# Landmark columns copied at register offsets instead of gathered by products, in a fused token-mixing, landmark-attention and expert network layer

## The diff under test

With 16 slots, TensorE no longer multiplies with `gather`; ScalarE and VectorE make the high and low parts of the 384 token columns, and then VectorE copies 16 columns (high and low parts, both halves: 128x4 elements each) of `XT` to its columns T + k, from offsets that it holds in 16 registers. The registers are read from a small row in four pieces during the first turns. The key projection waits for these copies. The part of the product `h` that adds x is computed earlier on TensorE, just ahead of `z`. The copies of the transposed values move from VectorE to ScalarE, before the step that takes `xt`; `split_x` moves behind `take_v`, and the low part of x moves from late in VectorE's turn to before the clamps of `cq`. At the start, sample 0 of x is loaded in the table block, the tables go on the queue of ScalarE ahead of the weights, the 16 loads of the value bias go to a later turn, the token weights are rounded before the attention weights, and the weights of the output phase are loaded one turn later and split two turns later.

```diff
@@ landmark_tables
-        weights_loads += [(a["bvz"][h % hpc * slots:(h % hpc + 1) * slots, h // hpc, 0:DA],
-                           ins["bv"][:, h * DA:(h + 1) * DA].broadcast_to([slots, DA])) for h in range(HA)]
...
         def _(sy):
-            for dst, src in loads:
-                sy.dma_start(dst, src).then_inc(loaded, 16)
             for dst, src in token_loads:
                 sy.dma_start(dst, src).then_inc(token_weights, 16)
+            for half in (slice(0, C), slice(C, P)):
+                sy.dma_start(a["x"][half, 0, :, :].rearrange("p l h -> p (l h)"),
+                             ins["x"][0:1].rearrange("n c l -> c (n l)")).then_inc(t.semaphore("a_x_loaded0"), 16)
...
         def _(act):
+            for dst, src in loads:
+                act.dma_start(dst, src).then_inc(loaded, 16)
             for dst, src in weights_loads:
                 act.dma_start(dst, src).then_inc(weights, 16)
...
+            if slots == SMALL:
+                link(ve.tensor_copy(t.rows[:, :], t.banks[1][0:1, 0:slots]))
...
+            if slots == SMALL:
+                mm = pe.matmul(t.banks[1][0:1, 0:slots], token[:, :], pick[:, 0:slots], start=True, stop=True)
...
@@ systems_phase
+        H_AHEAD = ("z", 0) if slots == SMALL else ("h", 0)
+        xl_made = Signal(sem("xl_made"), slots)
+        XW = T if slots == SMALL else TL
+        def take_turned(eng):
+            def step(x):
+                for i in range(NT * TB):
+                    eng.wait_ge(ready["t"].sem, ready["t"].upto(x, i))
...
+                    copy = eng.activation(dst, src, ACT.Copy) if slots == SMALL else eng.tensor_copy(dst, src)
+                    copy.then_inc(free["t"].sem, 1)
+            return step
...
-                pipeline(sy, [(3, load_txt), (7, store_z), (0, load_x), (0, load_weights), (4, store_h), (6, store_w),
+                pipeline(sy, [(3, load_txt), (7, store_z), (0, load_x), (1, load_weights), (1, load_value_bias), (4, store_h), (6, store_w),
...
                     for c in range(NT):
-                        pe.transpose(o[:, c * P:(c + 1) * P], XN[:, x.par, c, i * P:(i + 1) * P], t.ident[:, :])
-                    for c in range(NT):
+                        mm = pe.transpose(o[:, c * P:(c + 1) * P], XN[:, x.par, c, i * P:(i + 1) * P], t.ident[:, :])
+                    for c in range(NT if slots != SMALL else 0):
                         mm = pe.matmul(o[:, T:T + P], XN[:, x.par, c, i * P:(i + 1) * P], t.gather[:, c, :],
...
-                    pe.wait_ge(free["xt"].sem, free["xt"].upto(x))
+                    if stage == "ak" and slots == SMALL:
+                        pe.wait_ge(xl_made.sem, xl_made.upto(x))
+                    else:
+                        pe.wait_ge(free["xt"].sem, free["xt"].upto(x))
...
-            pipeline(pe, [(skew, step_of[stage](i)) for stage, i, skew in order], peel=8)
+            stages = [(skew, step_of[stage](i)) for stage, i, skew in order]
+            stages.insert(next(n for n, job in enumerate(order) if job[:2] == H_AHEAD), (2, h_input))
+            pipeline(pe, stages, peel=8)
...
-                    act.activation(XT[:, 0, i, :], ring.bank("xt", i)[:, 0:TL], ACT.Copy).then_inc(xt_high.sem, 1)
+                    act.activation(XT[:, 0, i, 0:XW], ring.bank("xt", i)[:, 0:XW], ACT.Copy).then_inc(xt_high.sem, 1)
...
-                pipeline(act, [(2, exp_k), (2, exp_q), (5, kernels_k), (4, norm2), (3, norm1), (4, take_xt),
-                               (5, kernels_q), (4, take("ak")), (4, take("aq")), (0, split_x), (4, take_v), (0, high_weights)],
+                pipeline(act, [(2, exp_k), (2, exp_q), (5, kernels_k), (4, norm2), (3, norm1), (5, take_turned(act)), (4, take_xt),
+                               (5, kernels_q), (4, take("ak")), (4, take("aq")), (4, take_v), (0, split_x), (2, high_weights)],
...
+            def load_rows(upto):
+                def step(x):
+                    if x.s == 0:
+                        for k in range(len(landmark_rows), upto):
+                            landmark_rows.append(ve.value_load(t.rows[0:1, k:k + 1], min_val=0, max_val=T - 1))
+                return step
...
+            def landmark_columns(x):
+                ve.wait_ge(free["xt"].sem, free["xt"].upto(x))
+                for k, row in enumerate(landmark_rows):
+                    ve.tensor_copy(XT[:, :, :, T + k:T + k + 1], XT[:, :, :, bass.ds(row, 1)]).then_inc(xl_made.sem, 1)
...
+            gap = [(1, low_x)] if CH == 2 else []
+            known = [(2, load_rows(8)), (3, load_rows(16)), (1, load_rows(3)), (2, load_rows(13))] if CH == 2 else []
...
-            pipeline(ve, head + dev[11:] + [(2, denominator)] + [(5, clamp("cq", i)) for i in range(CH)] + [
-                (5, take_turned), (4, low_xt), (2, inverse(0)), (2, inverse(1)), (2, y)] + near + [
+            pipeline(ve, head + dev[11:] + known[:2] + [(2, denominator)] + gap + known[2:3] + [(5, clamp("cq", i)) for i in range(CH)] + [
+                *turned, (4, low_xt), *columns, (2, inverse(0)), (2, inverse(1)), (2, y)] + near + [
```

More of the change, by code:

```diff
@@ L163, in landmark_tables @@
         spread = sb("spread", [NL, hpc, slots])
-        hot = sb("hot", [NL, T])
+        hot = sb("hot", [NL, T]) if slots != SMALL else None
         both = sb("both", [NL, 2])
@@ L205, in _ @@
         def _(sy):
-            for dst, src in loads:
-                sy.dma_start(dst, src).then_inc(loaded, 16)
             for dst, src in token_loads:
                 sy.dma_start(dst, src).then_inc(token_weights, 16)
+            for half in (slice(0, C), slice(C, P)):
+                sy.dma_start(a["x"][half, 0, :, :].rearrange("p l h -> p (l h)"),
+                             ins["x"][0:1].rearrange("n c l -> c (n l)")).then_inc(t.semaphore("a_x_loaded0"), 16)
         @block.scalar
         def _(act):
+            for dst, src in loads:
+                act.dma_start(dst, src).then_inc(loaded, 16)
             for dst, src in weights_loads:
                 act.dma_start(dst, src).then_inc(weights, 16)
-            act.wait_ge(weights, 16 * len(weights_loads))
-            for n in "qkv":
-                act.activation(a["attn_w" + n][:, 0, :, :], a["attn_wf" + n][:, :, :], ACT.Copy).then_inc(wa_high, 1)
             act.wait_ge(token_weights, 16 * len(token_loads))
@@ L224, in _ @@
             act.activation(a["res"][:, :, :], a["res_whole"][:, :, :], ACT.Copy)
+            act.wait_ge(weights, 16 * len(weights_loads))
+            for n in "qkv":
+                act.activation(a["attn_w" + n][:, 0, :, :], a["attn_wf" + n][:, :, :], ACT.Copy).then_inc(wa_high, 1)
             act.wait_ge(mask_ready, 2)
@@ L252, in _ @@
             ve.memset(a["bvz"][:, :, DA:R], 0.0)
-            link(ve.memset(t.gather[:, :, :], 0.0))
+            if slots != SMALL:
+                link(ve.memset(t.gather[:, :, :], 0.0))
             ve.wait_ge(loaded, 16 * len(loads))
@@ L262, in _ @@
             link(ve.tensor_copy(spread[:, :, :], pick[:, 0:slots].unsqueeze(1).broadcast_to([NL, hpc, slots])))
-            link(ve.tensor_scalar(hot[:, :], iota[:, :], token[:, 0:1], None, ALU.is_equal))
+            if slots != SMALL:
+                link(ve.tensor_scalar(hot[:, :], iota[:, :], token[:, 0:1], None, ALU.is_equal))
             link(ve.tensor_copy(both[:, 0:1], count[:, 1:2]))
@@ L267, in _ @@
             ve.wait_ge(product, 1)
-            for c in range(NT):
-                link(ve.tensor_copy(t.gather[:, c, 0:slots], t.banks[1][:, c * slots:(c + 1) * slots]))
+            if slots == SMALL:
+                link(ve.tensor_copy(t.rows[:, :], t.banks[1][0:1, 0:slots]))
+            else:
+                for c in range(NT):
+                    link(ve.tensor_copy(t.gather[:, c, 0:slots], t.banks[1][:, c * slots:(c + 1) * slots]))
             link(ve.tensor_copy(t.reg[:, 0:2], t.banks[2][:, 0:2]))
@@ L296, in _ @@
                       start=True, stop=True)
-            for c in range(NT):
-                mm = pe.matmul(t.banks[1][:, c * slots:(c + 1) * slots], hot[:, c * P:(c + 1) * P],
-                               pick[:, 0:slots], start=True, stop=True, skip_group_check=True)
+            if slots == SMALL:
+                mm = pe.matmul(t.banks[1][0:1, 0:slots], token[:, :], pick[:, 0:slots], start=True, stop=True)
+            else:
+                for c in range(NT):
+                    mm = pe.matmul(t.banks[1][:, c * slots:(c + 1) * slots], hot[:, c * P:(c + 1) * P],
+                                   pick[:, 0:slots], start=True, stop=True, skip_group_check=True)
             mm.then_inc(product, 1)
@@ L519, in systems_phase @@
         b_low = sem("b_weights_low")
+        bvz_loaded, bvz_made = sem("bvz_loaded"), sem("bvz_made")
         x_loaded = [sem(f"x_loaded{i}") for i in range(2)]
@@ L549, in systems_phase @@
         w_made = Signal(sem("w_made"), 1)
+        def take_turned(eng):
+            def step(x):
+                for i in range(NT * TB):
```

(62 more changed lines are left out.)

1 line of the change is left out of this document (removed).

## What the kernel has to compute

```
y = jax.nn.sigmoid(q) * num / den                 # num, den: einsum over positions with exp(w_bias * mask)
h = y @ out_w + out_b + _flatten(x)               # token mixing, then layer norm with ln_g, ln_b
h = jnp.concatenate([h, txt], axis=1)             # 384 tokens
...
Q, K, V = projections of _layernorm(h), 16 heads of 16
landmarks = K[:, :, landmark_idx, :]
C_Q = _sq_dists(Q, landmarks)
C_K = _sq_dists(K, landmarks)
Phi_Q, Phi_K = jnp.exp(-C_Q / temperature), jnp.exp(-C_K / temperature)
W_kernel = jnp.exp(-C_K[:, :, landmark_idx, :] / temperature) + REG * I
Z = jnp.einsum('bhnk,bhnd->bhkd', Phi_K, V)
Y = jnp.linalg.solve(W_kernel, Z)
out = (Phi_Q @ Y) / norm                          # then Wo, the residual, and a network of LoRA experts
```

## Where the time went without the edit

| | |
|---|---|
| median of 3 runs | 1722.96 us (1721.34 to 1723.96) |
| profiled execution: time, span | 1721.18 us, 1719.3 us |
| granted TensorE clock, mean | 0.987 |
| busy: TensorE, VectorE, ScalarE, GpSimd | 1623.6, 1334.1, 834.5, 443.3 us |
| stretch 0 to 100 us: TensorE busy | 42.8 us |
| stretch 400 to 600 us: TensorE, VectorE, ScalarE, GpSimd busy | 200.0, 176.0, 143.4, 93.9 us |
| one turn of the steady systems stage (450.70 to 474.20) | 23.50 us |

### One profiled run, no edit

The page is one execution under the profiler, slowest core; times in us unless marked ns, Lnnn a source line. Parts: engine busy times, 40 slices in busy tenths (PEclk is TensorE's granted clock), DMA queues, the critical chain, the costliest instruction groups (busy, mean ns, idle before and its releaser), DMA issues.

```text
span 1719.3 us, 34891 instructions
## 1 busy us (share of the span) xinstructions
PE 1623.6 (94%) x11116; PEld 1583.4 (92%) x11116; DVE 1334.1 (78%) x4362; ACT 834.5 (49%) x1680; POOL 443.3 (26%) x534
## 2 busy tenths in 40 slices
PE   1599999999999999998599999999999999999997
PEld 1499999999999999998599999999999999999996
DVE  2478888888889888897678888888888877667673
ACT  1476677676677776666233333333333333333331
POOL 1344444444454544443210110101101101011010
PEclk9999999999999999999699999999999999999998
DMA  4211222211222211201200102101111011011110
GB/s 118 79 55 53 70 69 67 73 52 55 69 69 72 69 48 59 88 27 58 67 28 30 57 30 64 56 28 56 51 37 56 28 56 59 28 56 39 46 38 21
DMA packets 73659, 93.67 MB, mean 54 GB/s; under 512 B 32318, under 2 KB 51712, under 8 KB 73568
## 3 DMA queue, kind: packets, MB, share of 16 engines
q1 hardware_dynamic: 71616, 91.05, 17.8%
q10 hardware_dynamic: 1952, 1.66, 0.4%
HBM read 53.30 MB, written 39.39 MB: 54 GB/s over the span
## 4 chain that ended last, share of the span: by engine, by line
PE 49%; DVE 1%; ACT 0%; DMA 0%; issue 0%; SPq 0%; DVEq 0%
PE bank L406 37%; PE bank L1573 3%; PE bank L1526 3%; PE bank L1514 2%; PE bank L1546 2%; PE bank L1559 1%; PE bank L1592 1%; DMA b_pq<-pq_spill 0%; DVE b_o L1698 0%; DVE b_zt L1742 0%; ACT b_xn L1647 0%; DVE b_nr L1694 0%; DVE b_zg L1810 0%; DVE b_st L1756 0%; ACT b_zt L1611 0%
## 5 line engine op out<-in xcount | busy, mean ns | idle before, releaser
L406 PE MATMUL bank<-w,b_hid 128*128 128x284 f32 x2304 | 324.1, 297 | 0.0
L406 PE MATMUL bank<-b_xt,w 128*128 128x384 f32 x1536 | 317.6, 342 | 0.0
L406 PEld LDWEIGHTS bank<-w,b_hid 128*128 128x128 f32 x2304 | 309.1, 189 | 0.0
L406 PEld LDWEIGHTS bank<-b_xt,w 128*128 128x128 f32 x1536 | 268.1, 189 | 0.0
L1638 ACT ACTIVATE b_hid<-bank 128x384 fp32r<-128x384 f32 x256 | 125.8, 492 | 259.6 <-PE bank L1573 259.6
L1679 POOL TENSOR_TENSOR b_h<-b_h,bo 128x768 f32<-128x768 f32 x32 | 59.2, 1850 | 611.3 <-DVE b_ot L1726 611.3
L1716 DVE SCALAR_TENSOR_TENSOR b_hid<-bank,b_hid 128x384 fp32r<-128x384 f32 x256 | 142.2, 556 | 28.8 <-ACT b_hid L1638 27.4
L662 PE MATMUL bank<-a_ew,a_ek 128*128 128x256 f32 x512 | 118.6, 385 | 15.3 <-ACT a_ek L785 15.3
L662 PEld LDWEIGHTS bank<-a_ew,a_ek 128*128 128x128 f32 x512 | 96.6, 193 | 28.4 <-ACT a_ek L785 16.0
L1066 DVE TENSOR_SCALAR a_ck<-bank,a_ln 128x384 f32<-128x384 f32 (+1 forms) x128 | 79.0, 623 | 53.0 <-PE bank L732 53.0
L925 POOL TENSOR_TENSOR a_ll<-a_kt,a_bd 128x128 fp32r<-128x128 f32 x128 | 107.7, 872 | 36.2 <-DVE a_kt L1038 36.2
(11 more groups left out here) (214 smaller groups left out, 3828.3 us busy)
## 6 DMA issues: line engine op xcount, KB each, us to landing
a_x<-in_x SPq DMA_DIRECT2D x64, 256.0 KB, 4.0
h_spill<-a_h SPq DMA_DIRECT2D x32, 384.0 KB, 4.3
pq_spill<-a_pq SPq DMA_DIRECT2D x32, 384.0 KB, 4.2
b_pq<-pq_spill SPq DMA_DIRECT2D x32, 384.0 KB, 3.5
b_h<-h_spill SPq DMA_DIRECT2D x32, 384.0 KB, 3.9
out<-b_out SPq DMA_DIRECT2D x32, 384.0 KB, 2.5
a_h<-in_txt SPq DMA_DIRECT2D x32, 128.0 KB, 2.1
a_pk<-in_w SPq DMA_DIRECT2D x1, 568.0 KB, 3.8
```

The costliest lines, as they stand in the source:

```text
L406: mm = pe.matmul(out, a, b, start=start and n == 0, stop=stop and n == len(passes) - 1)
```

## Forecast, written ahead of the run

TensorE, without gaps in the steady stage, was taken to bound the kernel at 23.5 us per turn. Gains of 13 us there and 15 us at the start sum to 28 us, giving 1695 us; range 1662 to 1722.

## Timing with the edit

The kernel now needs 2.2% less time.

The kernel after takes 1683.36 us (median of 4, 1681.78 to 1686.58) where the kernel before took 1722.26 us beside it: ratio 0.9775, 95% interval 0.9757 to 0.9793, 39 us faster. The profiled execution has a span of 1680.1 us against 1719.3, and a mean granted clock of 0.982 against 0.987.

A forecast was written before the change was run, and what follows sets the result against it.

The forecast's parts named there:

- 13 us from the steady systems stage: Steady systems stage: 0.4 us gained per sample, after the gap and the distances' wait, 13 us in all.
- 15 us from the start: Start: ScalarE's 5.04 us wait for x and the mixing products' 14.16 us mostly removed, less a later stall; 15 us gained.
- the bound of 43 us: TensorE, steady stage: gather products removed, 0.67 us per half, 1.34 us per sample, at most 43 us over 32 samples.
- what leaves TensorE counts as long as the next product need not wait: Steady systems stage: TensorE has no gaps, a 23.5 us turn is its work, so removed work counts unless the next product waits.
- the gap in front of the key projection: TensorE before the key projection: 2.7 to 3.7 us of hand-over and copies, partly filled, leave 0.3 to 1.2 us.
- the landmark matrix: Steady stage: the distances, following the keys 1.1 us sooner, may wait some tenths for this matrix.
- the x part of h: TensorE ahead of the key projection: about 1.1 us, with z's 1.36 us, to fill the wait for the copies.
- The stall that I had expected: Some turns after the start: the output weights' later conversion comes back as a stall; no separate size given.
- The other side: Copies at register offsets take 0.2 us or more, gap over 2 us, TensorE loses 1 us per sample net; 1740 us.

## Review

### Why the prediction was right in its time and wrong in its parts

The forecast was 1695 us, 28 us faster: 13 us from the steady systems stage and 15 us from the start. The kernel after took 1683 us, 39 us faster. The direction and the bound of 43 us were right; the two terms were not. Measured on the starts of the products of y with the output weights, which run once per sample, the steady stage gave 37.6 us from sample 2 to sample 31, and at sample 2 nothing was left of the lead from the start. That the time fell inside the range was partly luck: one term was 25 us too low, the other 15 us too high.

**The main cause.** In the steady stage TensorE works without a gap to speak of, and the change takes 1.34 us of gather products per sample from it. A turn, the time per sample in that stage, went from 23.50 to 22.17 us. With products of the same number and size put back on TensorE, their results read by nobody, and everything else as changed, the turn was 23.31 us and the time 1719.3 us: 36 of the 39 us hang on the removal, given the moves that cover the copies. That step of the prediction, that what leaves TensorE counts as long as the next product need not wait, was right. That the turn fell by the full 1.34 us is in part chance: a wait of 0.31 us is new in it, and about as much was saved elsewhere (with the products put back the turn was still 0.19 us below that of the kernel before).

**The step that was mis-sized: the gap in front of the key projection.** I expected the 16 copies to take 1.3 to 2.2 us and to leave TensorE 0.3 to 1.2 us of waiting. They took 1.24 us: one lasts about 0.165 us, but they start 72 ns apart, so whatever the register offset costs is inside those 72 ns (no run has such copies at fixed offsets). The wait was 0.31 us, at the low end of the range; I had counted from its middle. The duration of one small copy, 0.14 us, was the wrong ruler for sixteen that overlap; the distance between starts would have been the right one.

**The step that was missed: the landmark matrix.** I expected the distances to wait some tenths for GpSimd's matrix, since they come 1.1 us closer behind the keys once the part of the product h that adds x (the x part of h) is done earlier. They did not wait, because the change also moves the step that makes the low part of x away from that moment, a move to which the prediction gives no term. Before, this VectorE instruction with two inputs in SBUF, 2.0 us long, ran beside the four GpSimd instructions that make the matrix. One of the four then lasted 2.25 us and the other three about 0.46 us, 3.53 us together (451.67 to 455.20 in one turn); in the kernel after all four take 0.46 us, 1.72 us together. With the low part of x moved back alone, one of the four lasts 2.25 us again, the turn rises to 23.62 us and the time to 1719.1 us. The Trainium skill states the reason, in "SBUF — State Buffer", section "Who interferes with whom": a VectorE instruction with two SBUF inputs contends with a GpSimd instruction that reads SBUF, and whichever comes second is held. The trace agrees: with the low part of x moved back, the GpSimd instruction that starts 0.05 us behind it ends 0.28 us after its end, and the three behind that are no longer than without it. A second cause of about the same size is in that run's trace, 0.60 us of the 1.45 us by which its turn is longer: the late step also delays VectorE's low part of the queries, and with it the PSUM bank of the distances.

**What the fill is worth.** The prediction counted the x part of h, 1.1 us, as cover for the copies. That was right: with it back in its old place TensorE waited 1.1 us per turn for the copies and the time was 1716.8 us. With the copies alone in place of the products, and all the moves of the steady stage undone, TensorE lost 1.40 us per turn, 0.56 us ahead of the products z (to the copies of the transposed values, on VectorE again) and 0.84 us ahead of the key projection, and the time was 1722.2 us, the same as before, although the start of the change, which alone gave 10 us, was in it. So the removal alone bought nothing in the steady stage. Everything but the removal bought 2.4 us (the 1719.3 us with the products put back, beside 1721.7 us for the kernel before in the same session): the removal and the moves need each other. The prices of undoing each move do not add up: the low part of x moved back costs 1.45 us per turn, the x part of h 1.10 us, and all the moves together 1.43 us.

**The step that failed: 15 us from the start.** I counted the two waits seen in the trace before, 5.0 us for x and 14.2 us behind the output weights, as gain less a stall later. Compare again the starts of the products of y with the output weights: at sample 0 they lead the kernel before by 19 us, at sample 2 by nothing (99.89 against 99.78 us). The changes of the start alone, put into the kernel before, made it 10 us faster by the timed runs; there sample 2 comes at 92.27 us, 7.5 us ahead. Even there the lead falls, from 22.0 us at sample 0 to 7.5 us at sample 2. The stall that I had expected, and had put too low, is part of that: ScalarE converts 3.6 us of weights before the exponentials of sample 1, and GpSimd's subtractions hold VectorE's small instructions, one for 2.74 us instead of 0.17. With the weights of the output phase loaded and split early again in the kernel after, sample 1 came 17.7 us behind sample 0 instead of 25.8 us. But the granted clock differs too, 0.50 from 50 to 60 us with the start alone against full clock from 60 to 80 us in the kernel before, and no run separates the two.

The other 7.6 us are lost to the steady part of the change during the ramp, the first turns, where TensorE is not full and the chain through VectorE sets the pace: the low part of x, 2.0 us, ahead of the reciprocals in each turn, and register reads, 1.80 us of idle VectorE where three stand. With the low part of x moved back, sample 2 came at 95.56 us, 4.3 us sooner. The other 3.3 us fit the copies and the register reads: in the kernel with the copies alone and all the moves undone, sample 2 came at 96.37 us, 4.1 us behind the start alone. They were not split further among register reads, copies and the clock. No run has the steady part of the change without the start, so what the start is worth beside it is not shown. TensorE's granted clock is 0.51 from 70 to 75 us and 0.50, its 1.2 GHz level, from 75 to 90 us; it fell while the engine did nothing for the 6.3 us up to 74.71. The key, value and query products of x of one sample take 5.7 us there (77.93 to 83.61) and 2.9 us at full clock (105.56 to 108.48). The stretches of the kernel after (start and end, length, PE and PEld busy, VectorE, ScalarE, GpSimd busy, clock, DMA share, GB/s):

```profile
65.00:70.00 5.00, 1.35 (x10) 1.21 (x10) 3.06 (x6) 1.02 (x2) 3.64 (x5) 1.00 0.70 194
70.00:75.00 5.00, 0.29 (x1) 0.29 (x2) 4.93 (x6) 0.00 (x0) 1.07 (x1) 0.51 0.64 163
75.00:80.00 5.00, 5.00 (x17) 4.29 (x17) 2.02 (x10) 1.41 (x1) 0.00 (x0) 0.50 0.05 21
80.00:85.00 5.00, 4.23 (x19) 3.85 (x19) 1.57 (x6) 4.78 (x7) 2.17 (x1) 0.50 0.01 2
85.00:90.00 5.00, 5.00 (x13) 3.95 (x12) 4.80 (x10) 0.86 (x2) 3.01 (x2) 0.50 0.00 0
```

My own first explanation of the lost lead, that the weights now stand in the wrong turns, fell: with the weights loaded and split early again, the kernel took 1687.6 us, 4 us more than the change as made.

**The other side.** The way to a slower kernel that I named, copies of 0.2 us or more each, did not come: the sixteen took 1.24 us, 0.078 us each on average.

### What to carry to other kernels

When an engine is full, work taken from it pays its full time only if the step that replaces the work is covered: here 1.34 us of removed products paid 1.33 us per turn with all the moves, 0.23 us without the 1.1 us of other products that were moved into the new wait, and nothing with no move at all. Price a run of small independent instructions by the distance between their starts, and look at what runs on GpSimd beside every VectorE instruction that is moved: at the longest instruction of a group, since a mean of 0.92 us hid one of 2.25 us among three of 0.46 us. A lead at the start is worth what is left of it where the pipeline becomes full, so compare the same instruction sample by sample before counting it.

### What was not expected of the hardware

Sixteen VectorE copies of 128x4 elements at register offsets started 72 ns apart, while each lasts about 165 ns. They can be held too: in the ramp of the kernel after, from 93.19 us, they take 2.25 us, two of them 0.57 and 0.70 us, each of which ends 0.03 us after a GpSimd instruction of 0.72 us. Where the program reads three registers from SBUF, VectorE is idle for 1.80 us, 0.6 us each if they share it equally; the kernel with the start alone reads none and has no such gap. And the contention between VectorE and GpSimd works both ways: beside a 2.0 us VectorE instruction the first of four GpSimd instructions lasted 2.25 instead of 0.46 us and the other three 0.45 us as without it, and a 2.9 us GpSimd instruction stretched a 0.17 us VectorE instruction to 2.74 us, both ending within 0.03 us of each other.
